# x1 and x3 turned through a DRAM scratch and VectorE, with earlier x fetches and LayerNorm outputs

## What was changed

From unit 2 on, the DMA transposes of x1 and x3 are gone. ScalarE normalizes a tile as before and issues a plain write of it to a DRAM scratch, SyncE issues a read back in another shape (partition p gets 1024 contiguous values of the scratch), and VectorE transposes the tile in blocks of 32x32 into xT1 or xT3. The order of the 1024 values within a transposed tile differs thereby, and the host permutes the rows of the weights to match; for units 0 and 1 ScalarE writes its normalized rows in that order. In stages 1 to 3 the x1 tiles of the next unit are normalized and turned in the down part; in the later stages two of the four x1 turns stand in groups 4 and 5, and two at the head of the down part. The statistics of x1 move into groups 0 and 1, its normalization one group ahead, and ScalarE's c12_evict in the later down parts now comes ahead of x3's first normalization. The x fetches, GpSimd's small LayerNorm steps and the loads of the projection weights move with them.

```diff
@@ -50,6 +50,8 @@
...
            (slice(0, 4), slice(4, 9, 4), slice(5, 10, 4), slice(6, 11, 4), slice(7, 12, 4)))
 H_SUMS = ((2, 21, 1, 3, 12), (1, 3, 12, 2, 21))
+X1_READ = (11, 14, 17, 20)
 W_SUMS = (6, 7, 1, 3, 4)
...
@@ -153,8 +157,13 @@
...
         d_bo = sem("dbo")
+        d_w1 = [sem(f"dw1{j}") for j in range(4)]
+        d_w3 = [sem(f"dw3{j}") for j in range(4)]
         d_t1 = [sem(f"dt1{j}") for j in range(4)]
         d_t3 = [sem(f"dt3{j}") for j in range(4)]
+        v_t1 = sem("vt1")
+        v_t3 = sem("vt3")
         t_q = sem("tq")
...
@@ -284,18 +293,21 @@
         def x_here(u, again=False):
             if u == 1:
                 return 1
-            if again and u >= 2:
-                return 2 * u if u + 1 < units else 2 * u - 1
-            return {0: 1, 2: 2}.get(u, 2 * u - 3)
+            if again and u > ST:
+                return 2 * u - 3 if u + 1 < units else 2 * u - 4
+            return {0: 1}.get(u, max(u, 2 * u - 6))
         def x_sem(u, j):
...
         def x1_slot(u, j):
-            return xh_slot((3, 0, 2, 3)[j] if u > 2 else j)
+            if u == 2 and j < 2:
+                return stage[:, D * j:D * j + D]
+            return xh_slot((3, 0, 2, 3)[j] if u > ST + 1 else j)
         def rows(u, j):
...
@@ -314,6 +326,26 @@
...
             return sum(1 for m in range(n + 1) if slot(m) == slot(n) and keeps(m))
+        def turned(a, j):
+            return 4 * (a - 2) + j + 1
+        def scratch_out(third, a, j):
+            return scr_x[third, a, j].rearrange("(q p f) -> p q f", p=128, f=256)
+        def scratch_in(third, a, j):
+            return scr_x[third, a, j].rearrange("(p n) -> p n", n=D)
+        def xT_blocks(t, j):
+            return t[:].rearrange("p (c j t i) -> p i c j t", c=KC, j=4, i=4)[:, :, :, j, :]
+        def turn_order(t, first):
+            return t.rearrange("p (c q f) -> p q c f" if first else "p (q c f) -> p q c f", q=4, f=32)
         def block_no(p, m, i):
...
@@ -434,6 +466,14 @@
                 def after_x1(u, j):
                     eng.wait_ge(a_x1, 4 * u + j + 1)
+                def read_x1(u, j):
+                    eng.wait_ge(d_w1[j], 16 * (u - 1))
+                    eng.dma_start(out=x1_slot(u, j), in_=scratch_in(0, u, j)).then_inc(d_t1[j], 16)
+                def read_x3(u, j):
+                    eng.wait_ge(d_w3[j], 16 * (u - 1))
+                    eng.dma_start(out=xh_slot(j), in_=scratch_in(1, u, j)).then_inc(d_t3[j], 16)
                 def store_x2(u, j):
...
@@ -528,13 +566,21 @@
...
                             for j in range(4):
                                 store_x2(a, j)
-                            for j in range(4 if a + 1 < units else 0):
-                                after_x2(a, j)
-                                load_x(min(a + 2, units - 1), j)
-                        again = (12, 16) if a >= ST else (17, 18, 19, 20)
-                        if k in again and a and a + 2 < units:
-                            after_x1(a + 2, again.index(k))
-                            load_x(a + 1, again.index(k))
+                            for j in range(4):
+                                read_x3(a, j)
+                                if a + 1 < units:
+                                    after_x2(a, j)
+                                    load_x(a + 1 if a <= ST else min(a + 2, units - 1), j)
+                            for j in range(4 if a <= ST and a + 1 < units else 0):
+                                read_x1(a + 1, j)
+                                if a == ST:
+                                    after_x1(a + 1, j)
+                                    load_x(a + 2, j)
+                        if k in (9, 12) and ST <= a and a + 2 < units:
+                            after_x1(a + 2, k // 3 - 3)
+                            load_x(a + 1, k // 3 - 3)
+                        if k in X1_READ and ST <= a and a + 2 < units:
+                            read_x1(a + 2, X1_READ.index(k))
                 for i in range(4):
                     eng.wait_ge(d_f[i], 16 * units)
...
@@ -1106,6 +1153,18 @@
...
                         xT_cols(xT3 if third else xT1, j), src[:].rearrange("p (c s) -> p c s", s=128)).then_inc(v_cp, 1)
+                def x1_turn(a, j):
+                    eng.wait_ge(d_t1[j], 16 * (a - 1))
+                    eng.wait_ge(t_v, 2 * a)
+                    eng.transpose(
+                        xT_blocks(xT1, j), x1_slot(a, j).rearrange("p (i c f) -> p i c f", i=4, f=32)).then_inc(v_t1, 1)
+                def x3_turn(a, j):
+                    eng.wait_ge(d_t3[j], 16 * (a - 1))
+                    eng.wait_ge(*gu_done(a - 1))
+                    eng.transpose(
+                        xT_blocks(xT3, j), xh_slot(j).rearrange("p (i c f) -> p i c f", i=4, f=32)).then_inc(v_t3, 1)
                 def qk_mul(a, ch):
                     eng.wait_ge(t_k, 2 * a + ch + 1)
...
@@ -1264,9 +1325,11 @@
...
                         u_of(p, m)
                         w_of(p, m)
-                        if p + 2 < units:
-                            if m < 2:
-                                ln1(p + 2, m + 2)
+                        if p + 2 < units and m < 2:
+                            ln1(p + 2, 2 * m)
+                            ln1(p + 2, 2 * m + 1)
+                        if p + 2 < units and 4 <= m < 6:
+                            x1_turn(p + 2, m - 4)
                         if m >= 4:
                             first_sums(p, m - 4)
...
@@ -1412,6 +1475,9 @@
...
                         ln3(a, 0)
                         x2(a, 1)
+                    if rest and a + 1 < units:
+                        x1_turn(a + 1, 2)
+                        x1_turn(a + 1, 3)
                     comb_u(p, 0)
                     if rest:
...
@@ -1421,28 +1487,52 @@
...
                         x2(a, 3)
                         ln3(a, 3)
+                    first = p < ST and p + 2 < units
+                    if first:
+                        ln1(p + 2, 0)
+                    plain = p < ST and a < units
                     comb_wr(p, 0)
+                    if plain:
+                        x3_turn(a, 0)
+                    if first:
+                        ln1(p + 2, 1)
                     second_sum(p, 1)
                     comb_c11(p, 0)
+                    if plain:
+                        x3_turn(a, 1)
                     ln4(p, 0)
                     second_sum(p, 3)
                     second_sum(p, 12)
+                    if first:
+                        ln1(p + 2, 2)
                     comb_c22(p, 0)
+                    if rest:
+                        x3_turn(a, 0)
                     ln4(p, 2)
                     second_sum(p, 2)
                     second_sum(p, 21)
+                    if first:
+                        ln1(p + 2, 3)
+                    if rest:
+                        x3_turn(a, 1)
                     comb_u(p, 1)
+                    if a < units:
+                        x3_turn(a, 2)
                     comb_w(p, 1)
+                    if a < units:
+                        x3_turn(a, 3)
                     if ST <= a < units:
                         xs_sums(a)
-                    if p + 3 < units:
-                        ln1(p + 3, 0)
                     comb_wr(p, 1)
-                    if p + 3 < units:
-                        ln1(p + 3, 1)
+                    if first:
+                        x1_turn(p + 2, 0)
+                        x1_turn(p + 2, 1)
                     comb_c11(p, 1)
                     ln4(p, 1)
                     comb_c22(p, 1)
+                    if first:
+                        x1_turn(p + 2, 2)
+                        x1_turn(p + 2, 3)
                     ln4(p, 3)
...
@@ -1489,6 +1579,9 @@
...
                     for k in range(HCN):
                         h_mul(p, k)
+                        if p == 1 and k < 2 and units > 2:
+                            x1_turn(2, 2 * k)
+                            x1_turn(2, 2 * k + 1)
                         for m in PAIRS.get(p, ()):
                             late = k - max(0, 2 * m - 1)
...
@@ -1546,9 +1639,6 @@
...
                         downs(p)
                         continue
-                    if a + 1 < units:
-                        for j in range(4):
-                            ln1(a + 1, j)
                     y_evict(0)
                     y_evict(1)
...
@@ -1576,20 +1666,23 @@
...
                     if a == 1:
                         eng.wait_ge(t_t, turn(0, 0, j) + 1)
-                    if a == 2:
+                    if a == 2 and j >= 2:
                         eng.wait_ge(t_t, turn(1, 1, j) + 1)
-                    if a > 2 and j == 1:
+                    if 2 < a <= ST + 1:
+                        eng.wait_ge(v_t3, turned(a - 1, j))
+                    if a > ST + 1 and j == 0:
+                        eng.wait_ge(v_t3, turned(a - 2, 3))
+                        eng.wait_ge(v_t1, turned(a - 1, 3))
```

(137 more changed lines are left out.)

11 lines of the change are left out of this document (4 added, 7 removed).

## The program it belongs to

```python
def _layernorm(x, axis=-1, eps=1e-5):
    m = jnp.mean(x, axis=axis, keepdims=True)
    v = jnp.var(x, axis=axis, keepdims=True)
    return (x - m) / jnp.sqrt(v + eps)
...
# attention: D_MODEL 1024, H 16 heads of hd 64, SEG 512, DIL 4
Q = x @ Wq + bq
K = x @ Wk + bk
V = x @ Wv + bv
...
Qs = split(Q)[:, :, :, offs, hidx, :]   # each head keeps one row of four
Ks = split(K)[:, :, :, offs, hidx, :]
Vs = split(V)[:, :, :, offs, hidx, :]
scores = jnp.einsum('bnshd,bnshd->bnsh', Qs, Ks) * scaling
probs = jax.nn.softmax(scores, axis=2)
attn = probs[..., None] * Vs
...
return out @ Wo + bo
...
# ffn: hidden size 3072, weights are int32 times 1/127
gate = jnp.einsum('bsd,hd->bsh', x, wg)
up = jnp.einsum('bsd,hd->bsh', x, wu)
h = jax.nn.silu(gate) * up
return jnp.einsum('bsh,dh->bsd', h, wd)
...
# the layer
x = x + _layernorm(attn(_layernorm(x)))
x = x + _layernorm(ffn(_layernorm(x)))
```

## The kernel as it stood

| quantity | value |
|---|---|
| median time of 3 runs | 2284.86 us (2275.3 to 2291.8) |
| time of the profiled execution | 2255.53 us |
| its span, slowest core | 2254.0 us (cores 2221.7 to 2254.0) |
| mean granted TensorE clock, that core | 0.986 |
| TensorE (PE) busy | 2109.4 us, 94% |
| VectorE (DVE) busy | 1576.7 us, 70% |
| ScalarE (ACT) busy | 725.8 us, 32% |
| GpSimd (POOL) busy | 440.3 us, 20% |
| DMA queue of the transposes (q10) | 118848 packets, 29.98 MB, 11.1% of 16 engines' span |
| DMA queue of SyncE's loads and stores (q1) | 165632 packets, 354.49 MB, 52.8% |

### Profiler output for the unedited kernel

One profiled execution on the slowest core, in us unless ns is written; L12 is line 12 of the kernel. 1 busy time (PEld: TensorE's weight loads), 2 busy tenths in 40 slices (PEclk: granted clock), 3 DMA queues, 4 the chain that ended last, 5 costly groups with the idle time before them and its releaser, 6 DMA issues.

```text
span 2254.0 us, 43479 instructions; the slowest of 8 cores (2221.7 to 2254.0 us)
## 1 busy us (share of the span) xinstructions
PE 2109.4 (94%) x12411; PEld 1216.2 (54%) x12618; DVE 1576.7 (70%) x3040; ACT 725.8 (32%) x1109; POOL 440.3 (20%) x970
## 2 busy tenths in 40 slices
PE   6998789999999999989999999999999999999997
PEld 4543334444456565554656656565565656557573
DVE  6534665665667878768786877868788786868763
ACT  3321212323234243332424334242333424233321
POOL 4231112022020311203022030311203031120301
PEclk9998899999999999999999999999999999999998
DMA  9999898999979879898997989889998988977672
GB/s 192 159 205 227 143 217 173 189 251 191 266 160 214 227 216 266 186 223 211 237 248 190 262 196 226 220 209 265 208 252 207 217 228 200 258 196 224 151 249 38
DMA packets 310056, 473.26 MB, mean 210 GB/s; under 512 B 139712, under 2 KB 143808, under 8 KB 309824
## 3 DMA queue, kind: packets, MB, share of 16 engines
q1 hardware_dynamic: 165632, 354.49, 52.8%
q0 software_dynamic: 25344, 85.99, 23.6%
q10 hardware_dynamic: 118848, 29.98, 11.1%
HBM read 407.45 MB, written 85.98 MB: 219 GB/s over the span
## 4 chain that ended last, share of the span: by engine, by line
PE 69%; DMA 12%; DVE 7%; issue 5%; ACTq 3%; ACT 2%; POOL 0%; SPq 0%; DVEq 0%; POOLq 0%
PE pf L856 16%; PE pf L867 12%; PE pf L955 8%; PE pa L955 7%; PE pa L743 6%; PE pa L856 6%; DMA gu<-scr_s 6%; PE pf L840 5%; PE pf L844 5%; ACTq L1619 2%; DMA xT<-xh 1%; DVE bn L1089 1%; ACTq L1624 1%; PE pa L808 1%; DVE bn L1090 1%
## 5 line engine op out<-in xcount | busy, mean ns | idle before, releaser
L856 PE MATMUL pf<-xs,gu 128*128 128x256 bf16 x3072 | 386.7, 274 | 22.9 <-DMA gu<-scr_s 21.5
L867 PE MATMUL pf<-xT,gu 128*128 128x512 bf16 x1473 | 356.4, 382 | 12.8 <-DMA gu<-scr_gu 9.4
L856 PEld LDWEIGHTS pf<-xs,gu 128*128 128x128 bf16 x3072 | 300.3, 98 | 86.9 <-issue 36.3
L572 POOL TENSOR_SCALAR stats<-stats 128x1 f32<-128x1 f32 (+2 forms) x189 | 79.9, 423 | 1304.8 <-DVE stats L1092 1298.7
L867 PEld LDWEIGHTS pf<-xT,gu 128*128 128x128 bf16 x1536 | 150.7, 98 | 169.3 <-issue 14.5
L1689 ACT ACTIVATE silu<-uw 128x256 bf16<-128x256 f32 x192 | 79.9, 416 | 324.6 <-DVE uw L1236 168.6
L743 PE MATMUL pa<-xT,wqkv_sb 128*128 128x512 bf16 x708 | 169.1, 384 | 13.0 <-DMA xT<-xh 9.0
L955 PE MATMUL pa<-wd_sb,h 128*128 128x512 bf16 x694 | 160.2, 379 | 3.3 <-DVE hx L1350 0.7
L955 PE MATMUL pf<-wd_sb,h 128*128 128x512 bf16 x704 | 159.3, 379 | 2.4 <-DVE uw L1375 1.3
L1177 DVE TENSOR_TENSOR h<-silu,pf 128x512 bf16<-128x512 bf16 x96 | 65.9, 687 | 135.0 <-PE pf L844 110.9
L1689 ACT ACTIVATE silu<-pf 128x512 bf16<-128x512 f32 x192 | 91.4, 488 | 183.9 <-PE pf L867 167.0
(11 more groups left out here) (135 smaller groups left out, 3369.3 us busy)
## 6 DMA issues: line engine op xcount, KB each, us to landing
gu<-scr_s SPq DMA_DIRECT2D x672, 256.0 KB, 5.2
x<-x SPq DMA_DIRECT2D x120, 512.0 KB, 6.2
gu<-scr_gu SPq DMA_DIRECT2D x192, 256.0 KB, 5.0
out<-x SPq DMA_DIRECT2D x64, 512.0 KB, 3.7
out<-y POOLq DMA_DIRECT2D x49, 512.0 KB, 6.5
gu<-wgu POOLq DMA_DIRECT2D x48, 512.0 KB, 11.4
out<-yx POOLq DMA_DIRECT2D x15, 512.0 KB, 7.3
wqkv_sb<-wqkv POOLq DMA_DIRECT2D x12, 512.0 KB, 9.7
```

Source lines behind the costliest of these rows:

```text
L572: eng.tensor_scalar(st(ve, w), stats[:, mv + 1:mv + 2 * w:2], eps, None, ALU.add).then_inc(g_ch, 1)
L856: ins = eng.matmul(bank[:, 256 * g:256 * g + 256], w[:, o:o + 128], rhs[:, c, :], start=(i < 3 and g == 0 and c == 0), stop=(c == 3), skip ...
L867: ins = eng.matmul(bank[:], w[:, 128 * kc:128 * kc + 128], half(xT3, kc), start=(kc == 0), stop=(kc == KC - 1))
```

## Timing with the edit

The kernel now needs 8.1% more time.

The changed kernel is slower: 2455.7 us, median of 4 runs (2451.49 to 2458.31), against 2280.08 us, median of 4, for the kernel before (2253.11 to 2291.8). The ratio is 1.0811, with a 95% interval of 1.0713 to 1.0909.

A forecast was written before the change was run, and what follows sets the result against it. TensorE, busy for 94% of the span, was taken to bound the kernel. From 2284.9 us, gains of 13, 5 and 14 us and a 4 us charge gave 2256.9, stated as 2256 us, range 2222 to 2296.

The forecast's parts named there:

- VectorE's bill: Groups and down parts: 112 turns at 1.3 us, 146 us in all, mostly hidden in VectorE's free time; 4 us charged.
- The strongest way to a slower time: In-order VectorE's turns wait for DRAM, delaying combines or h 4 us in 14 stages: about 2312 us; slower by over 1%: 0.16.
- 13 of the 16.9 us: Down parts: setting ScalarE's eviction into y ahead of x3's normalization and replacing transpose issues by plain writes gains 13 us.
- The waits for loads from scr_s: Products of the groups: TensorE's 21.5 us of waits fall by only 5 us, since the scratch moves each tile twice.
- unit 2's earlier normalization: Second stage: TensorE's 9.0 us wait for a transpose of x1 goes, plus 5 us of clock: 14 us gained.

## Afterwards

### Why the prediction was wrong

It forecast 2256 us, faster by 1.3%, and the kernel took 2455.7 us, slower at a ratio of 1.0811.

**The step that failed was VectorE's bill.** The prediction estimated 1.3 us for a turn of 128x1024, put eight of them into each stage, found 14 of 65 us free in the down part and 13 in the groups, and charged 4 us in all for what would not hide. The length of the turns alone cost about 110 us. Three things were wrong in it. A turn took 2.44 us. The window taken for the down part began right but was 26 us too long and took in the head of the next groups: VectorE had 6.2 us free in the down part's own 38.6. And free time is not room: with two turns moved from each later down part into the groups, the down parts became 41 us shorter and the groups 42 us longer, and the kernel stayed at 2449 to 2462 us.

**The main cause is the length of the turns in VectorE's ordered program.** Six turns to a down part are 14.7 us, and with two statistics moved out VectorE's work there rose from 32.4 to 44.7 us while TensorE needs some 37 us. The length of the turn alone was changed in two runs: at 2.44 us the kernel took 2455.7 us (and 2452.8 on the chip of these two runs, with two turns of each later stage standing elsewhere), at 1.24 us (the same columns written contiguously) 2366 to 2380, and at 0.75 us (a quarter of the columns) 2339 to 2358. So about 110 us of the loss come with it, and 82 of these by the scattered output; the loss is 176 us by the medians, and some 196 beside the 2256 us that the kernel before took on that chip. What remains, some 65 to 85 us, has other causes, told below. TensorE's waits have a price beyond themselves, which the prediction put at nothing: its granted clock fell from 1.00 to 0.90 in such a down part, and 12 products that take 2.75 us took 5.28 right behind a wait of 7.7 us.

The Trainium skill, "Vector Engine (DVE) Microarchitecture Reference", section 5.2, has for 4-byte words that a stream in which every element steps 24 words on costs 2.50 to 2.51 ns a column, against 1.054 ns when all streams are contiguous, and that small steps cost more than large ones. Here the output was of 2-byte elements stepping 8 bytes: 2.38 ns a column, and 1.21 contiguous, which is close to both.

**The strongest way to a slower time was named, but by another mechanism.** The prediction's rival had the turns wait for a write and a read through busy queues, for 2312 us. In the changed kernel VectorE waited for these reads 19 us in all; it was busy, not waiting. With short turns it did wait for them, 91 us in all, but when the combines were set ahead of these turns its waits for the tiles of x3 fell from 82 to 26 us, and the kernel did not become faster.

**A gain was read into the wrong cause.** The prediction took 13 of the 16.9 us that TensorE waited for an eviction into y, by setting it ahead of x3's normalization on ScalarE. With short turns and that order TensorE still waited 17.1 us for it, 11 times. The eviction waits for VectorE's fourth update of x: before the change, in stage 8, ScalarE was done with the normalization and idled 3.85 us until that update was there. So its place behind the normalization was not what held it up, and the 13 us were not there to gain.

**Two gains were there.** The waits for loads from scr_s, 21.5 us, went almost altogether, where 5 us were forecast, and with short turns the groups ran 19 us below the kernel before. The gate and up part of stage 1, where the prediction saw 14 us to gain from unit 2's earlier normalization, went from 119.4 to 113.9 us, and to 104.8 with short turns; no run took that normalization apart from the rest.

**What else was lost, and not foreseen.** GpSimd's wait for x3's last turn, moved ahead of y's LayerNorm and store in the three stages that reload weights, cost some 17 us by the parts of the trace: put back alone, with the loads behind it, the kernel took 2435 and 2437 us. In stages 1 to 3 the x1 chain now runs through VectorE, GpSimd and ScalarE within the down part, which takes 61 and 67 us in stages 1 and 2 where it took 37; without the long turns, the reload wait and the wait for x's fetch it still took 51 and 49. That this is the chain itself is argued, as no run took it out. With all three taken away the kernel was still 2.4% slower than before the change (1.4 to 3.5%). Of that rest TensorE waits 45.7 us for the last evictions, where it was 1.8 before. They need a store of y, which took 9.1 us to land in the later down parts and 6.1 before. In the changed kernel it took 8.7 us where it went out beside scratch reads and fetches of x, and 6.0 in the two stages where it went out over 13 us behind them. So these transfers are the likely cause; no run took them away.

### What to carry to other kernels

Before work is moved onto an engine, cut the trace at the bounds of the stage where it will stand and take the free time from there: 6 of 38 us is another answer than 14 of 65. Where an engine hands work to and fro with the bound one, its idle share is not room: here 4.9 us of turns put among such handovers made the groups 4.2 us longer in each stage. When a transpose has to write with a step, measure its time in that form first; writing in that order cost as much here as the turn itself, 1.2 us each.

### What the runs showed of the hardware

- A VectorE transpose of 128x1024 bf16 in blocks of 32x32 took 1.24 us written contiguously, and 2.44 us written to every fourth element.
- TensorE ran at its lower clock right behind a wait of 7.7 us: granted clock 0.50, and 5.28 us for 12 products of 128x512 that took 2.75 us otherwise.
- The DMA transposes that were replaced used 11.1% of the 16 engines' time for 29.98 MB; the scratch writes used 4.2% for the same bytes (the reads come on top of that), and the median load from scr_s landed in 4.5 us in place of 5.2.
- A 512 KB store took 8.7 us to land on the mean where it was issued among scratch reads and fetches of x, and 6.0 us where it was issued over 13 us behind them.
